# Folds by half chunks, another bank for the last picks, z scaled by VectorE, one diagonal for D and another warm-up, in a state-space and expert layer on eight cores

### What is the reference?

```python
x = x + tanh(g_xattn) * mamba(ctx, layernorm(x), ...)   # x: 4 x 512 x 512, ctx: 4 x 512 x 256
x = x + tanh(g_ffn) * moe(layernorm(x), ...)

def mamba(hidden, z, ...):
    u = silu(causal_conv4(in_proj_w @ hidden) + conv_b)          # 512 channels
    dt_lo, B, C = split(x_proj_w @ u)                            # 16, 16, 16 rows
    delta = softplus(dt_proj_w @ dt_lo + dt_proj_b)
    state = state * exp(delta * A) + (delta * u) * B             # step by step; 16 states a channel
    y = sum over states(state * C) + D * u
    return (y * silu(z)).T

def moe(x):       # 8 experts, 2 a token, and a shared one; 512 -> 128 -> 512
    combine = the two best of softmax(x @ gate_w.T), made to sum to 1
    h = gelu(x @ wd[e].T + bd[e]) * combine[:, e]
    return sum over e(h @ wu[e].T) + combine @ bu + gelu(x @ ws_d.T + bs_d) @ ws_u.T + bs_u
```

### Which lines change?

Five things. (1) The fold of a chunk is split into two half chunks of two blocks, each behind the wait for its own blocks, with the skip term as a step of its own ahead; the last lead sum and the last pick move forward, to before and behind the second half of chunk 1. (2) The last pick writes bank 0 (the bank of the lead sums) instead of bank 4, so its wait for the second gate goes. (3) z is scaled by its mean and deviation on VectorE, in four steps ahead of the first "start", instead of on GpSimd. (4) D becomes one full 128 x 128 diagonal for each chunk, so the skip term is one matmul instead of four of 32 rows. (5) The warm-up at the start is eight matmuls of 128 columns instead of three of 256, and the first parameters are loaded from the queue of SyncE, behind the first half of the inputs, instead of from ScalarE's. Two more: `shift` and `rstd` lie in the tile `dd`, and `units_until` gets a term, `max(0, j - 16)`, for j from 0 to 16.

```diff
@@ -74,7 +75,7 @@
-    return min(len(LEADS), AHEAD + 2 * j)
+    return min(len(LEADS), AHEAD + 2 * j + max(0, j - FASTER_FROM))
...
@@ -87,6 +88,7 @@
                 yield from (("multiply", i) for i in range(*(FIRST_MULTIPLIES[c, step])))
+    yield from (("z", c) for c in range(NW))
     yield "start", 0
...
@@ -219,18 +221,24 @@
         if m == FOLD_FIRST_AT:
-            yield "fold", 0
+            yield "skip", 0
+            yield "fold", (0, 0)
+            yield "fold", (0, 1)
     yield from (("down", (e, 0)) for e in (4, 5))
-    yield "fold", 1
+    yield "skip", 1
+    yield "fold", (1, 0)
+    yield "sum", pairs - 1
+    yield "fold", (1, 1)
+    yield "pick", NW - 1
     yield from (("down", (e, 0)) for e in (0, 1))
-    yield "sum", pairs - 1
     yield from (("down", (e, 0)) for e in (2, 3))
-    yield "pick", NW - 1
     yield from (("down", (e, 0)) for e in (6, 7))
...
     yield from (("down", (e, 1)) for e in range(0, DOWN_BEFORE_FOLD))
-    yield "fold", 2
+    yield "skip", 2
+    yield "fold", (2, 0)
+    yield "fold", (2, 1)
     yield from (("down", (e, 1)) for e in range(DOWN_BEFORE_FOLD, 8))
...
@@ -268,6 +276,7 @@
 Y_BANK = 4
+PICK_BANKS = (4, 4, 4, 0)
 STAT_BANK, MEAN_BANK = 6, 7
...
@@ -276,7 +285,7 @@
 WARM_BANK = 4
-WARM_AT_START = 3
+WARM_AT_START = 8
...
@@ -539,6 +548,8 @@
                 sp.dma_start(ctx_in[:, k, :], ctxT[k * P:(k + 1) * P]).then_inc(in_loaded[k], DMA)
+                if k == 0:
+                    sp.dma_start(per_p[:, 0:N_FIRST], per_partition[:, 0:N_FIRST]).then_inc(first_loaded, DMA)
             sp.dma_start(per_p[:, N_FIRST:], per_partition[:, N_FIRST:]).then_inc(rest_loaded, DMA)
...
@@ -626,10 +637,6 @@
                 nc.gpsimd.tensor_tensor(z_rstd[:], z_rstd[:], minus_half.broadcast_to([P, NW]), ALU.pow).then_inc(z_scale, 1)
-                for c in range(NW):
-                    pool.wait_ge(z_scale, 2)
-                    nc.gpsimd.tensor_scalar(z[:, c, 0:HALF], z[:, c, 0:HALF], z_mv[:, c, 0:1], z_rstd[:, c:c + 1], ALU.subtract, ALU.mult
-                                            ).then_inc(z_scale, 1)
...
@@ -651,11 +659,8 @@
             pool.wait_ge(diag_a_ready, NW)
-            for r in range(BLOCKS):
-                rows = slice(r * BLOCK, (r + 1) * BLOCK)
-                nc.gpsimd.tensor_tensor(diag_d[rows], ident[rows, None, rows].broadcast_to([BLOCK, NW, BLOCK]),
-                                        d_skip[rows, :, None].broadcast_to([BLOCK, NW, BLOCK]), ALU.mult).then_inc(diag_d_ready, 1)
-                pool.wait_ge(diag_d_ready, r + 1)
+            nc.gpsimd.tensor_tensor(diag_d[:], ident[:, None, :].broadcast_to([P, NW, P]), d_skip[:, :, None].broadcast_to([P, NW, P]), ALU.mult
+                                    ).then_inc(diag_d_ready, 1)
             centre_x()
...
@@ -716,7 +721,6 @@
-            act.dma_start(per_p[:, 0:N_FIRST], per_partition[:, 0:N_FIRST]).then_inc(first_loaded, DMA)
             act.wait_ge(first_loaded, DMA)
...
@@ -929,6 +933,11 @@
+            def scale_z(c):
+                dve.wait_ge(z_scale, 2)
+                nc.vector.tensor_scalar(z[:, c, 0:HALF], z[:, c, 0:HALF], z_mv[:, c, 0:1], z_rstd[:, c:c + 1], ALU.subtract, ALU.mult
+                                        ).then_inc(z_scaled, 1)
+
             def keep_mean():
...
@@ -965,7 +974,7 @@
                 blocks = slice(c * BLOCKS, (c + 1) * BLOCKS)
-                nc.vector.scalar_tensor_tensor(h0[:, blocks, :].rearrange("p j s -> p (j s)"), ps[:, Y_BANK, HALF:HALF + NS], lead_flag[:, 0:1],
+                nc.vector.scalar_tensor_tensor(h0[:, blocks, :].rearrange("p j s -> p (j s)"), ps[:, PICK_BANKS[c], HALF:HALF + NS], lead_flag[:, 0:1],
                                                first[:, blocks, :].rearrange("p j s -> p (j s)"), ALU.mult, ALU.mult).then_inc(h0_ready, 1)
...
@@ -1133,7 +1144,7 @@
                 for _ in range(n):
-                    nc.tensor.matmul(ps[:, WARM_BANK, 0:HALF], ones[:, 0:P], ones[:], start=True, stop=True)
+                    nc.tensor.matmul(ps[:, WARM_BANK, 0:P], ones[:, 0:P], ones[:, 0:P], start=True, stop=True)
...
@@ -1223,10 +1234,8 @@
                     pe.wait_ge(h0_ready, c)
-                if c == NW - 1:
-                    pe.wait_ge(x2_ready, 2)
                 for r in range(BLOCKS):
-                    last = nc.tensor.matmul(ps[:, Y_BANK, HALF + r * OWN:HALF + (r + 1) * OWN],
+                    last = nc.tensor.matmul(ps[:, PICK_BANKS[c], HALF + r * OWN:HALF + (r + 1) * OWN],
                                             lead_sum[:, c % 2, r * P:(r + 1) * P], pick[:], start=True, stop=True)
...
@@ -1243,10 +1252,9 @@
                 if c == 0:
-                    pe.wait_ge(diag_d_ready, BLOCKS)
-                pe.wait_ge(h0_ready, 3 if c < 2 else NW)
-                for rows in quadrants:
-                    nc.tensor.matmul(ps[rows, Y_BANK, 0:HALF], diag_d[rows, c, :], u[rows, c, HALF:L], start=True, stop=False)
+                    pe.wait_ge(diag_d_ready, 1)
+                pe.wait_ge(h0_ready, 3)
+                nc.tensor.matmul(ps[:, Y_BANK, 0:HALF], diag_d[:, c, :], u[:, c, HALF:L], start=True, stop=False)
...
@@ -1257,22 +1265,21 @@
-            def sum_blocks(c):
-
-                add_skip(c)
-                if halves_weighed(HALVES * BLOCKS * (c + 1)) > 0:
-                    pe.wait_ge(weighed_dve, halves_weighed(HALVES * BLOCKS * (c + 1)))
-                pe.wait_ge(weighed_pool, weighed_until(BLOCKS * (c + 1), False))
-                add_states(c, range(BLOCKS), range(OWN)).then_inc(folded, 1)
+            def sum_blocks(c, part):
+
+                last = BLOCKS * c + 2 * (part + 1)
+                if halves_weighed(HALVES * last) > 0:
+                    pe.wait_ge(weighed_dve, halves_weighed(HALVES * last))
+                pe.wait_ge(weighed_pool, weighed_until(last, False))
+                ins = add_states(c, range(2 * part, 2 * part + 2), range(OWN))
+                if part == 1:
+                    ins.then_inc(folded, 1)
...
                 if part == 0:
-                    pe.wait_ge(weighed_pool, weighed_until(BLOCKS * c + 2, False))
-                    if halves_weighed(HALVES * (BLOCKS * c + 2)) > 0:
-                        pe.wait_ge(weighed_dve, halves_weighed(HALVES * (BLOCKS * c + 2)))
-                    add_states(c, range(2), range(OWN))
+                    sum_blocks(c, 0)
                 if part == 1:
...
@@ -1326,8 +1333,8 @@
                 if c == 0:
-                    if DOWN_BANKS[e] == LEAD_SUM_BANK:
-                        pe.wait_ge(lead_sum_ready, NW)
+                    if DOWN_BANKS[e] == PICK_BANKS[-1]:
+                        pe.wait_ge(h0_ready, NW)
                     if DOWN_BANKS[e] in LEAD_BANKS:
```

More of the change, by code:

```diff
@@ L58 @@
 AHEAD = 11
+FASTER_FROM = 16
 GATE_AT = {18: 0, 21: 1, 29: 2}
@@ L356, in mamba_moe_kernel @@
         diag_a = sb("diag_a", [P, NW, NS, P])
-        diag_d = sb("diag_d", [P, NW, BLOCK])
+        diag_d = sb("diag_d", [P, NW, P])
         fold = sb("fold", [P, BLOCK])
@@ L412, in mamba_moe_kernel @@
         diag_t = sb("diag_t", [P, 2, TT, P])
-        rstd = sb("rstd", [P, HALF])
-        shift = sb("shift", [P, HALF])
+        shift, rstd = dd[:, 0, 0, 0], dd[:, 0, 0, 1]
         x2 = sb("x2", [P, NW, HALF])
@@ L496, in mamba_moe_kernel @@
         z_act = sem("z_act")
+        z_scaled = sem("z_scaled")
         bt_ready = sem("bt_ready")
@@ L530, in mamba_moe_kernel @@
         POOL_CONSTS = 12 + NX
-        CENTRED, Z_SCALED, ROUTE_GAP, ROUTE_STEPS = 2, 2 + NW, 11, 20
+        CENTRED, ROUTE_GAP, ROUTE_STEPS = 2, 11, 20
         NORM_VAR, NORM_MEAN, NORM_STEPS = 2, 3, 4
@@ L643, in gate_z @@
                 pool.wait_ge(z_act, 3)
+                pool.wait_ge(z_scaled, NW)
                 nc.gpsimd.tensor_tensor(z_gate[:], z_gate[:], z[:, :, 0:HALF], ALU.mult).then_inc(z_ready, 1)
@@ L767, in exp_z @@
             def exp_z():
-                act.wait_ge(z_scale, Z_SCALED)
+                act.wait_ge(z_scaled, NW)
                 nc.scalar.activation(z_gate[:], z[:, :, 0:HALF], ACT.Exp, scale=-1.0).then_inc(z_act, 1)
@@ L1010, in _ @@
                     keep_mean()
+                if what == "z":
+                    scale_z(k)
                 if what == "keep":
@@ L1350, in _ @@
                 if what == "fold":
-                    sum_blocks(k)
+                    sum_blocks(*k)
                 if what == "skip":
```

### What does the profiler show before the change?

The page is one execution under the profiler, slowest core; times in us unless marked ns, Lnnn a source line. Parts: engine busy times, 40 slices in busy tenths (PEclk is TensorE's granted clock), DMA queues, the critical chain, the costliest instruction groups (busy, mean ns, idle before and its releaser), DMA issues.

```text
span 144.2 us, 2248 instructions; the slowest of 8 cores (138.9 to 144.2 us)
## 1 busy us (share of the span) xinstructions
PE 125.0 (87%) x738; PEld 65.3 (45%) x738; DVE 110.0 (76%) x186; ACT 84.3 (58%) x177; POOL 105.7 (73%) x88
## 2 busy tenths in 40 slices
PE   6499986997996998895679975989999999999990
PEld 5144631433343433341244332668567688544430
DVE  6002998399984889999999999659891269988872
ACT  3104936996767399999894585298992126451000
POOL 5899941999999999599999999999990025750000
PEclk9999999999998699999999999995999999999999
DMA  3989600429987405779532393000000000000101
GB/s 111 213 243 303 253 15 8 145 39 225 279 224 297 77 16 93 130 221 419 169 71 53 100 413 141 7 0 0 5 0 0 0 0 7 0 0 0 73 0 73
DMA packets 5775, 15.94 MB, mean 111 GB/s; under 512 B 586, under 2 KB 1386, under 8 KB 5124
## 3 DMA queue, kind: packets, MB, share of 16 engines
q1 hardware_dynamic: 5620, 15.72, 37.1%
q10 hardware_dynamic: 144, 0.08, 0.2%
HBM read 11.05 MB, written 0.56 MB: 80 GB/s over the span
## 4 chain that ended last, share of the span: by engine, by line
PE 45%; POOL 20%; ACT 10%; DVE 10%; DMA 7%; issue 4%; SPq 2%; POOLq 0%; DVEq 0%
PE ps L1391 11%; PE ps L1336 11%; POOL states L670 9%; POOL states L694 7%; DVE u L909 6%; PE ps L1255 5%; PE ps L1144 5%; PE ps L1198 4%; DMA states<-in_ctxT 3%; DMA dd_own<-dd 3%; POOL diag_a L670 3%; ACT ps L821 2%; PE ps L1229 2%; ACT lead_sum L792 2%; SPq L566 2%
## 5 line engine op out<-in xcount | busy, mean ns | idle before, releaser
L1198 PE MATMUL ps<-diag_a,suffix 128*128 128x512 f32 x64 | 34.7, 644 | 2.8 <-DVE lead L959 2.1
L821 ACT ACTIVATE ps<-dd_own,per_p 128x255 f32<-128x255 f32 x64 | 27.9, 470 | 1.6 <-DVE states L979 0.8
L670 POOL TENSOR_TENSOR states<-dd_own,b_own 128x1024 f32<-128x1024 f32 x12 | 28.1, 2366 | 0.0
L800 ACT ACTIVATE ps<-ps 128x512 f32<-128x512 f32 x32 | 18.6, 585 | 11.2 <-PE ps L1198 11.1
L979 DVE TENSOR_TENSOR_SCAN states<-ps,states 128x512 f32<-128x512 f32 x20 | 24.3, 1214 | 0.5 <-POOL states L687 0.5
L694 POOL TENSOR_TENSOR states<-states,c_own 128x1024 f32<-128x1024 f32 x10 | 23.7, 2383 | 0.0
L959 DVE TENSOR_TENSOR lead<-ps,du_t 128x512 f32<-128x512 f32 x32 | 21.6, 676 | 1.2 <-ACT ps L800 1.2
L1336 PE MATMUL ps<-x,w_down 128*128 128x256 f32 x72 | 19.6, 414 | 0.3 <-issue 0.3
L1198 PEld LDWEIGHTS ps<-diag_a,suffix 128*128 128x128 f32 x64 | 10.3, 193 | 12.8 <-issue 11.7
L1391 PE MATMUL ps<-w_up,diag_a 128*128 128x512 f32 x36 | 15.9, 592 | 0.0
L1336 PEld LDWEIGHTS ps<-x,w_down 128*128 128x128 f32 x72 | 14.0, 206 | 3.7 <-issue 1.9
(11 more groups left out here) (141 smaller groups left out, 186.6 us busy)
## 6 DMA issues: line engine op xcount, KB each, us to landing
dd_own<-dd SPq DMA_DIRECT2D x16, 256.0 KB, 4.5
w_down<-in_down_w SPq DMA_DIRECT2D x2, 1152.0 KB, 10.9
states<-in_down_rows SPq DMA_DIRECT2D x1, 2048.0 KB, 8.2
w_up<-in_up_w SPq DMA_DIRECT2D x1, 1280.0 KB
z<-in_xz SPq DMA_DIRECT2D x1, 1024.0 KB, 12.2
w_up<-in_up_w SPq DMA_DIRECT2D x1, 1024.0 KB
states<-in_in_wT SPq DMA_DIRECT2D x2, 256.0 KB, 4.4
states<-in_ctxT SPq DMA_DIRECT2D x2, 256.0 KB, 5.5
```

The lines of the kernel that those rows point to most:

```text
L670: nc.gpsimd.tensor_tensor(block_states(j).rearrange("p (s l) -> p s l", l=HALF), dd_own[:, j % DD_RING, 1, None, :].broadcast_to([P, OWN, ...
L800: nc.scalar.activation(bank, bank, ACT.Exp).then_inc(lead_exp, 1)
L821: nc.scalar.activation(decay_bank(h)[:, k * HALF + 1:(k + 1) * HALF], dd_own[:, j % DD_RING, 0, 1:HALF], ACT.Exp, scale=a_own[:, j, s:s + ...
L1198: nc.tensor.matmul(ps[:, bank, :], suffix[:, c, t * P:(t + 1) * P], diag_a[:, c, g * GROUP:(g + 1) * GROUP, :].rearrange("p n e -> p (n e) ...
```

### How fast was the old version?

| | us |
|---|---|
| median of 3 runs | 146.15 (145.75 to 146.52) |
| the profiled execution | 145.98 |
| its span, slowest core (core 3) | 144.2 |
| spans of cores 0 to 7 | 141.3, 142.1, 138.9, 144.2, 143.9, 139.0, 142.2, 138.9 |
| TensorE busy on core 3 | 125.0 (87%) |
| VectorE, GpSimd, ScalarE busy on core 3 | 110.0, 105.7, 84.3 |

### Did it help?

The kernel now needs 2.9% less time.

The kernel after takes 141.73 us, the one before took 145.95 us beside it: a ratio of 0.971 (95% interval 0.966 to 0.976), 2.9% faster. One of the four executions after took 155.22 us, with the mean granted clock of cores 2 and 3 at 0.82, and does not count in the ratio; the other three took 141.32 to 142.07 us.

The account below looks back on a forecast made before the run. The slowest core was taken to set the time; 2.2 (start) + 1.1 (fold and diagonal) + 0.2 (z) + 1.0 (clock) = 4.5 us, from 146.15 to 141.6 us, range 139.0 to 144.3.

Parts of the forecast that it names:

- the longer warm-up: At the start on core 3: eight narrower matmuls fill TensorE's idle gap, two or three instead of seven slow passes, 2.2 us.
- The feared delay of the second half: At the start: later first parameters delay the inputs' second half; part of the strongest contrary way, 147.0 us; slower had 0.04.
- The clock: Core 3 in 97 to 102 us, granted clock 0.66, some 1.7 us lost: denser folds may spare that, counted 1.0 us.
- the single diagonal: Near the end on core 2, with the fold: the full diagonal takes 0.1 us more off.
- the early last sum and pick: The earlier last pick removes 1.8 us of VectorE idleness and lets the third gate keep pace; alone worth nothing.
- The fold: the term of 1.0 us: Near the end on core 2: half chunks put sixteen of 32 passes (1.93 us) before GpSimd's wait, about 1.0 us off.
- z: counted as 0.2 us won: Scaling z takes 4.84 us off GpSimd; VectorE has 2.1 us of idleness for the four scalings; 0.2 us counted.
- a transfer would swallow the time taken off GpSimd: GpSimd's second outer product waits for a transfer landing at 37.55 us, so scaling z counts only 0.2 us.

### Why the total was right and some of its terms were not

**The main cause.** The time is that of the slowest of eight cores, and before, a core could lose time in three places: a late first projection (up to 3.5 us behind the best core), and falls of TensorE's granted clock to half, near 44 us and near 92 to 100 us. In the profiled execution the change removes all three, and no core got faster than the best had been (138.9 us before, 139.0 us after). With the new start alone the kernel took 144.75 us, since cores that began in time still lost to the clock (143.2 us on the slowest, at a mean clock of 0.961); with everything but the new start it took 143.63 us, since the late cores stayed late at a clock of 1.000. Both together took 141.73 us, against 145.95 us before. The rest of the path did not change: from ScalarE's first chunk to the end, cores that keep their clock take 129.6 us before and 129.7 us after.

**The start: the place right, the size nearly, the means short.** The prediction gave the longer warm-up 2.2 us, for two or three slow passes in place of seven; at 0.42 us for each pass saved that is 1.7 to 2.1 us. The whole new start is worth 1.9 us on top of the rest, and 1.3 us by the medians on the old kernel (its interval allows 1.0 to 3.2 us). The warm-up is only part of it: alone it took 145.3 us, 0.7 us less than before, as the projection still waited for inputs until 6.3 to 6.7 us on four cores. The other part is the load of the first parameters behind the first half of the inputs, which the prediction only counted as a risk: in the whole change that half has landed by 4.8 to 5.2 us, where the warm-up ends. Alone the moved load was worth nothing (146.04 us), with idleness of up to 1.3 us left behind the short warm-up. The feared delay of the second half does not show: on the cores that wait for that half, it ends the wait at 8.2 to 8.8 us in the whole change, and at 8.6 to 9.2 us with the longer warm-up and the old load.

**The clock: right in kind, too small, and by other steps.** It was counted as 1.0 us, by denser folds. All but the start is worth 2.4 us on the old kernel, at a clock of 1.000, and as the path behind the first chunk is as long as before, that is the clock's share. It is not the folds: with whole folds put back the kernel took 141.47 us and the clock held. Two other steps hold it.

Near 44 us it is the single diagonal, which the prediction priced at 0.1 us. GpSimd makes it in 1.04 instead of 1.81 us, ScalarE is released sooner, and TensorE waits 0.7 instead of 1.2 us ahead of the first pick. In the five profiled kernels with D in four blocks 19 of 40 cores fell there, in the five with one diagonal none. With the new start and the full diagonal alone the kernel took 141.82 us, as long as the whole change, against 144.75 us with the start alone.

Near 92 to 100 us it is the early last sum and pick, which the prediction called worth nothing alone. In the five profiled kernels with the late order 22 of 40 cores fell there, in the five with the early order none. With the new start and the early order alone (the skip term a step of its own) the kernel took 142.12 us, though six cores fell at 44 us. On top of start and diagonal the medians do not resolve its worth.

What of that order the clock answers to is open. With the early order TensorE was busy for 6.1 to 8.0 of 8 us there and the clock held; on the cores where it fell it was busy for 7.4 to 8.0 us. With whole folds it waited 1.85 us ahead of 86 us and again ahead of 97.7 us and kept its clock. And a wait does not decide it on each core: with the new start alone, behind waits of 1.18 and 1.19 us one core kept 2.4 GHz and the other dropped to 1.2 GHz, and a third kept its clock behind 1.68 us.

**The fold: the term of 1.0 us was wrong.** The prediction halved 1.93 us because half of the 32 passes go ahead of the wait. But a half fold goes to two of the four groups of 32 output partitions, and its 16 passes took 1.85 to 1.92 us in the trace, as long as all 32. From GpSimd's release of the fold to its end are 1.9 us, as before. The trace of the kernel before had the price, in the last chunk, which it folds in parts of two blocks (core 2):

```profile
101.50 1.92 PE L1255 MATMUL ps<-diag_a,fold 128*32 128x256 f32 x16
```

The Trainium skill, in "TensorE: Matmul & The Clock Gate", Part 3, says that small matmuls at different tile positions run concurrently in the array; this trace agrees, with 32 passes over four groups in 1.93 us and 16 over two in 1.92.

**z: counted as 0.2 us won, it costs 0.8 us of the path.** The prediction took 2.1 us of idleness on VectorE as room for four scalings; they took 3.1 us, since one of them lasted 2.15 us instead of 0.40 while GpSimd was in an outer product. From ScalarE's first chunk to the first injection are 34.3 us with z on VectorE and 33.5 us with z left on GpSimd; to the end of the core it is 129.7 against 128.7 us (129.1 us on one core). The kernel with z left on GpSimd took 141.06 us, with an interval that overlaps that of the whole change, so in the total the loss is not resolved. Before, the way to the first injection was 34.4 us (9.33 to 43.71 on core 2): the single diagonal wins 0.9 us and the scalings give 0.8 back. The prediction also held that a transfer would swallow the time taken off GpSimd. It does, for the most part: in the whole change GpSimd waits 4.2 us for one, though ahead of its first outer product and not of the second. The Trainium skill, in "GPSIMD Engine Reference", section 1, lists GpSimd's interfaces to SBUF as shared with VectorE, with contention for VectorE's instructions in a two-port mode or with two inputs in SBUF. The 2.15 us beside 0.40 fit a shared interface; whether this scaling is such an instruction, no run here shows.

**The sum.** 4.5 us were forecast and 4.2 came, and that they lie so close is luck in part: the fold's 1.0 us came to nothing, the diagonal's 0.9 us went to the scalings of z, and a clock term of 2.4 us instead of 1.0 made up for what was missing. The total was nearer than its parts.

### What carries over to other kernels?

Compare all cores before the slowest one: if the best core of the same program is 5 us ahead, ask what the others lost, and from removing such losses expect no more than that core's time. Several losses that strike now one core and now another must all go before the slowest core shows any of them in full. A small step on one engine can be worth more than its own time: 0.8 us less on GpSimd shortened a wait of TensorE, and with it went the fall of the clock behind that wait. A fold over column groups is priced by the groups that run side by side, not by its passes; and an idle slot on VectorE is not free for an operation that runs beside GpSimd's.

### What was not expected of the hardware?

TensorE's granted clock fell to half near 44 us behind waits of about 1.2 us, on some cores and not on others with the same order and waits, and on no profiled core where that wait was 0.7 us; elsewhere it held behind waits of 1.85 us. A 128 x 256 scaling on VectorE took 2.15 instead of 0.40 us beside a GpSimd product, and on every core the first of four scalings took 2.14 to 2.24 us. Behind the same warm-up, passes were fast after a gap of 1.36 us (16 in 7.13 us) and slow after gaps of 1.28 and 1.66 us (16 in 9.27 and 9.12 us). The profile's granted clock does not show such slow passes: it reads 1.00 in 6 to 13 us on core 3 of the kernel before, where the first of them took 0.85 us each and the later ones 0.43 us.
